# Adaptive layer norm block on one core: weight tables with pair tables on GpSimd, whole chunks behind chosen units, and the second attention loop in plain order

## The chip, the core and the metric

The kernel runs on one core of one Trainium2 chip. The metric is the device time of one execution in microseconds (us), of the whole program on that core; the time is the median of several executions. TensorE (PE) multiplies, VectorE (DVE) and ScalarE (ACT) do elementwise work, GpSimd (POOL) does elementwise work and issues a few DMAs, SyncE (SP) issues most DMAs. Each engine runs its own instructions in order and waits on semaphores.

## What is computed

```python
x = L0_attn_X                                   # (2, 2048, 512), f32
sa, ca, ga, sb, cb, gb = (silu(c) @ wmod)       # per batch, 512 each; ga, gb at least 0.25 in size
h = layernorm(x) * (1 + ca) + sa
Q = relu(rope_rotate(h @ W_Q))                  # rope on the first 64 features
H = tanh(Q + hh_b)
out = group_norm(H, 32 groups) * gn_weight + gn_bias
x = x + ga * swapaxes(out, -2, -1).reshape(2, 2048, 512)
h = layernorm(x) * (1 + cb) + sb
w = lut[idx]                                    # gate, up: (1376, 512), down: (512, 1376), 16 values
x = x + gb * ((silu(h @ w_gate.T) * (h @ w_up.T)) @ w_down.T)
```

## The kernel before

The 4096 rows are worked in eight blocks of 512 (`BLK`), four per batch. Every product is made of three half precision products (`SPLIT`: high by high, high by low, low by high), so each operand exists as a high part and a rest ("hi" and "lo"). A matmul instruction is 128x512.

The program runs in this order: attention of batch 0 (four blocks) with the first weight tables beside it; then four feed forward groups g = 0 to 3, each of two blocks (`S` = 2, index s). A group has 11 steps j of gate and up (22 units, u = 2j + s; a unit is 24 matmuls), of which the last is short (`gate_up_last`), and then `down` (8 products of 33 matmuls). Attention of batch 1 is woven into the gate/up units of g = 1.

**The weight tables.** The weights are 33 chunks (`NCH`) of 128x512: 22 for gate and up and 11 for down. The first 22 (`SUMMED`) are made by matmuls before the feed forward stage. The 11 down chunks are made during the gate/up units of g = 0, from the indices of a chunk, as a selection over 16 table values by the four bits of an index: ACT makes 8 pair tables (`pair_tables`: for each pair of values, one of the two by the lowest bit, `low_bit`); DVE makes three masks and then selects 8 to 4, 4 to 2, 2 to 1 with 7 `copy_predicated` (`select`), and casts the result to the high part (L871); POOL subtracts it to get the rest (`table_lo`). `w_built` counts finished chunks. Two sets of pair tables alternate (`pairs`, in `work` and in `R`), and the masks lie in `xa`.

In this stage each unit also has, for its own result: `silu` on ACT, `hidden` on DVE (reads PSUM), `hid_hi` on ACT, and the rest of hid on POOL (L466). PE may start unit u when hidden(u - 2) is done, since two pairs of PSUM banks alternate. Before the change DVE does half a chunk behind each hidden: `build_first` (masks, low_bit of the next chunk, first level of selection) behind odd units and `build_second` (two levels and the cast) behind even ones, and ACT does four of the eight pair tables in each unit. ACT's order in a unit is hid_hi(u), silu(u + 1), pair tables.

`down` waits for its tables chunk by chunk (L1221 to L1222), only in its first product. The load of the next rows into `xa` waits for all tables (SP, `w_built` of `NCH`), as `xa` holds the masks; the statistics on DVE and `norm` on ACT follow it, and PE transposes these rows between the second and the third down product.

**The second attention loop (g = 1).** A turn q handles one attention block and four gate/up units. PE: `project` (tiles 0 to 3; a tile waits till DVE has taken the last but one), two units, `transpose_x` of the next block, two units, `transpose_g`. `transpose_g` writes the four transposed pieces k to two banks, so pieces 2 and 3 wait for `residual` of pieces 0 and 1 on DVE. The order written out before the change puts tile 0 of the next projection, or `gate_up_last` in the last turn, between pieces 0, 1 and pieces 2, 3. On DVE `residual` is split likewise, with units' `hid_lo` and `hidden` between. When all four pieces are added, SP stores the block (L397) and, behind that in its queue, loads the next block into `xa` (L249).

Of the kernel before, what the change touches and what calls it, by code (L numbers as in the profile page):

```python
# [56 lines left out]
SUMMED = AHEAD * NB + 6  # L57
V, HALF, Q4 = LUT // 2, P // 2, P // 4
# [37 lines left out]
def build(nc, x, wq, hh_b, gn_w, gn_b, lut, idx, c_t, wmod, cos, sin, out):  # L96
# [6 lines left out]
    with ExitStack() as ctx:  # L103
# [113 lines left out]
        bit_ready = sem("bit_ready"); w_hi = sem("w_hi");  # L217
# [7 lines left out]


# [182 lines left out]
        def _(pool):  # L409
# [27 lines left out]

            def table_lo(w, par):
# [23 lines left out]

            for u in range(S * J):
# [20 lines left out]
        def _(act):  # L484
# [71 lines left out]
            def pair_tables(w, par, part):  # L556

                if part == 0:
                    act.wait_ge(bit_ready, w - SUMMED + 1)
                    act.wait_ge(w_built, w - 1 if w > SUMMED + 1 else SUMMED - 1)  # L560
                for g in range(4 * part, 4 * part + 4):
                    ins = nc.scalar.activation(pairs[par][g], bit[par], ACT.Identity,
                                               bias=lutS[:, 2 * g:2 * g + 1], scale=lutD[:, g:g + 1])
                if part == 1:
                    ins.then_inc(pairs_ready, 1)
# [159 lines left out]
        def _(dve):  # L725
# [94 lines left out]
            def residual(n, r, to=(), ks=range(K)):  # L820

                dve.wait_ge(rows_added[r], 16 * (n // 2 + 1))
                for k in ks:
# [24 lines left out]
            def select(g, level):  # L848

                span = 1 << level  # L850
                alone()
                for at in range(0, 8, 2 * span):
                    ins = v.copy_predicated(g[at], mask[level], g[at + span])
                step(ins)

            def build_first(w, par):
# [4 lines left out]
                if w + 1 < NCH:  # L861
# [3 lines left out]
                select(pairs[par], 0)  # L865

            def build_second(w, par):

                select(pairs[par], 1)
                select(pairs[par], 2)  # L870
                v.tensor_scalar(W[0][:, bass.ds(w * BLK, BLK)], pairs[par][0], 1.0, None, ALU.mult) \  # L871
# [540 lines left out]
```

## Time and profile before

| what | value |
|---|---|
| median of three executions | 1020.22 us (1019.86 to 1024.31) |
| the profiled execution | 1024.31 us, span 1022.5 us |
| PE busy | 929.9 us, 91% |
| DVE busy | 605.7 us, 59% |
| ACT busy | 430.9 us, 42% |
| POOL busy | 142.9 us, 14% |
| chain that ended last, by engine | PE 68%, DVE 17%, issue 5%, ACT 5%, DMA 3%, POOL 1% |
| mean granted clock of PE | 0.965 |

The span goes from the first to the last instruction in the profile. A busy share is a mean over stages with different limits, so it does not say what a change in one stage is worth. The chain is followed back from the last instruction, at each step to what released it. In a timeline row the bracket at the end is the idle time of the engine ahead of the row and what ended it; rows of one kind in a row are merged (x4). An instruction can start before the one ahead has ended, so lengths add up to a little more than the distance of starts.

### The profile page before, as it was taken

Reading aid. Unit: us, or ns where it says so; the run is one execution under the profiler, and the core shown is the slowest. Engines: PE = TensorE matmul, PEld = TensorE weight load, DVE = VectorE, ACT = ScalarE, POOL = GpSimd, SP = SyncE. Lnnn points to the kernel's source line nnn. Section 1 sums busy time; section 2 is a strip of 40 time slices with the busy share of each in tenths; the row PEclk is TensorE's granted clock in tenths of the full one; section 3 lists DMA queues with packets and bytes.
Section 4 is the critical chain, followed back from the end, with each engine's and each line's share of the span. In section 5 each row is a group of like instructions: output and inputs, shape, how many; then the busy total and the mean of one; then the engine's idle time right before and its main releaser. Section 6 shows DMA issues by size and latency. Waiting matters only on the chain.

```text
span 1022.5 us, 12879 instructions
## 1 busy us (share of the span) xinstructions
PE 929.9 (91%) x4364; PEld 435.0 (43%) x4364; DVE 605.7 (59%) x1375; ACT 430.9 (42%) x652; POOL 142.9 (14%) x131
## 2 busy tenths in 40 slices
PE   5569678868999989999999998999999999999998
PEld 1234334333444434444444444444444444444443
DVE  5799989995899973238988863412223432222312
ACT  3375847478777732255256223222223331222200
POOL 3311202032233321121022001010000110000000
PEclk9789788989999999999999998999999999999999
DMA  8658366721001032241523305140000203000001
GB/s 280 186 123 227 83 205 167 244 63 31 21 21 31 11 124 83 72 142 34 164 51 114 83 27 200 40 146 0 0 0 1 72 31 103 0 0 0 7 35 42
DMA packets 33738, 83.44 MB, mean 82 GB/s; under 512 B 2848, under 2 KB 2976, under 8 KB 30624
## 3 DMA queue, kind: packets, MB, share of 16 engines
q1 hardware_dynamic: 32544, 74.54, 22.1%
q0 software_dynamic: 1152, 8.39, 4.4%
q8 instruction: 21, 0.34, 0.1%
q14 instruction: 21, 0.17, 0.1%
HBM read 64.04 MB, written 18.87 MB: 81 GB/s over the span
## 4 chain that ended last, share of the span: by engine, by line
PE 68%; DVE 17%; issue 5%; ACT 5%; DMA 3%; POOL 1%; SPq 0%; DVEq 0%; ACTq 0%
PE ps L1187 34%; PE ps L1223 22%; DVE hid L840 4%; PE ps L1154 4%; DMA xa<-x_dram 3%; PE ps L1176 2%; DVE st L759 2%; PE ps L1142 2%; PE ps L1199 2%; DVE R L826 1%; POOL work L436 1%; ACT h L500 1%; ACT xa L490 1%; PE ps L1234 1%; DVE gs L747 1%
## 5 line engine op out<-in xcount | busy, mean ns | idle before, releaser
L1187 PE MATMUL ps<-h,w_all 128*128 128x512 f16 x1920 | 418.2, 380 | 3.3 <-ACT w_all L552 2.5
L1187 PEld LDWEIGHTS ps<-h,w_all 128*128 (+1 forms) x1920 | 188.1, 98 | 230.8 <-ACT w_all L552 3.0
L1223 PE MATMUL ps<-w_all,hid 128*128 128x512 f16 x1056 | 231.9, 382 | 0.4 <-DVE w_all L1069 0.4
L1223 PEld LDWEIGHTS ps<-w_all,hid 128*128 128x128 f16 x1056 | 103.9, 98 | 125.5 <-issue 3.8
L879 DVE SCALAR_TENSOR_TENSOR hd<-ps,col,sg 128x512 f32<-128x512 f32 x80 | 59.9, 749 | 129.1 <-ACT sg L522 128.7
L522 ACT ACTIVATE sg<-ps,col 128x512 f32<-128x512 f32 x80 | 54.7, 684 | 173.4 <-PE ps L1187 173.0
L904 DVE SCALAR_TENSOR_TENSOR hd<-ps,col,gbB 128x512 f32<-128x512 f32 x32 | 24.0, 751 | 145.2 <-PE ps L1223 144.8
L1154 PE MATMUL ps<-WQ,work 128*128 128x512 f16 x384 | 87.0, 385 | 14.4 <-POOL work L436 11.2
L490 ACT ACTIVATE xa<-xa,ln_sb 128x512 f32<-128x512 f32 x60 | 43.9, 803 | 123.1 <-DVE ln_sb L769 123.1
L1176 PE MATMUL ps<-hid,w_all 128*128 128x512 f16 x352 | 85.5, 403 | 9.6 <-DVE hid L840 8.6
L537 ACT ACTIVATE hid<-hd 128x512 f16<-128x512 f32 (+1 forms) x88 | 54.8, 626 | 88.0 <-DVE hd L879 69.5
L840 DVE TENSOR_SCALAR hid<-hid 128x1024 f16<-128x1024 f16 x176 | 78.7, 503 | 6.1 <-PE ps L1176 6.1
L436 POOL TENSOR_TENSOR h<-h,h 128x512 f16<-128x512 f32 x32 | 37.6, 1194 | 316.7 <-ACT h L507 316.7
L1142 PE MATMUL ps<-ident,xa 128*128 128x128 f32 x240 | 37.8, 311 | 42.7 <-ACT h L500 25.8
L897 DVE TENSOR_TENSOR hid<-hd,hid 128x512 f32 (+1 forms) x66 | 45.3, 691 | 47.4 <-ACT hid L537 47.4
L436 POOL TENSOR_TENSOR work<-h,work 128x512 f16<-128x512 f32 x32 | 44.4, 1405 | 205.8 <-ACT work L507 198.3
L500 ACT ACTIVATE h<-ps,vec 128x512 f32<-128x512 f32 x64 | 47.9, 775 | 38.7 <-PE ps L1142 21.0
L1154 PEld LDWEIGHTS ps<-WQ,work 128*128 128x128 f16 x384 | 37.5, 99 | 60.2 <-issue 13.3
L1176 PEld LDWEIGHTS ps<-hid,w_all 128*128 128x128 f16 x352 | 36.1, 104 | 56.7 <-issue 10.3
L552 ACT ACTIVATE w_all<-ps 64x512 f16<-64x512 f32 x88 | 51.9, 590 | 12.3 <-PE ps L1176 11.4
L1142 PEld LDWEIGHTS ps<-ident,xa 128*128 128x128 f32 x240 | 31.5, 159 | 50.7 <-ACT h L500 28.6
L759 DVE BATCH_NORM_STATS2 st<-xa 128x6 f32<-128x512 f32 x60 | 37.0, 680 | 11.8 <-DMA xa<-x_dram 11.8
(113 smaller groups left out, 765.6 us busy)
## 6 DMA issues: line engine op xcount, KB each, us to landing
R<-x_dram SPq DMA_DIRECT2D x16, 1024.0 KB, 6.9
xa<-x_dram SPq DMA_DIRECT2D x14, 1024.0 KB, 5.7
hid<-idx_dram SPq DMA_DIRECT2D x44, 256.0 KB, 5.7
R<-bias_dram POOLq DMA_DIRECT2D x8, 1024.0 KB, 8.7
out_dram<-R SPq DMA_DIRECT2D x32, 256.0 KB, 2.2
x_dram<-R SPq DMA_DIRECT2D x7, 1024.0 KB, 5.1
w_all<-wmod_dram SPq DMA_DIRECT2D x6, 1024.0 KB, 12.7
h<-idx_dram SPq DMA_DIRECT2D x11, 256.0 KB, 2.6
```

The lines of the kernel that those rows point to most:

```text
L436: nc.gpsimd.tensor_tensor(lo[:, k], h32[:, k % 2], hi[:, k], ALU.subtract).then_inc(lo_ready, 1)
L500: nc.scalar.activation(h32[:, k % 2], bank(banks[k % len(banks)]), ACT.Identity, bias=vec[:, shift, k, b:b + 1], scale=vec[:, scale, k, b: ...
L522: nc.scalar.activation(sg[:, s], bank(GU[2 * s]), ACT.Silu, scale=c_is).then_inc(silu_ready, 1)
L537: nc.scalar.activation(hid[0][:, bass.ds((j * S + s) * BLK, BLK)], hd[:, s], ACT.Copy) \
L759: ins = v.bn_stats(st[:, a], x_[:, a])
L840: ins = v.tensor_scalar(onehot[par][:, v_], idx16[par], float(v_), None, ALU.is_equal)
L879: v.scalar_tensor_tensor(hd[:, s], bank(GU[2 * s + 1]), c_kappa, sg[:, s], ALU.mult, ALU.mult) \
L1142: ins = nc.tensor.transpose(bank(banks[k % len(banks)])[:, a * P:(a + 1) * P], x_[:, a, k * P:(k + 1) * P], ident[:])
L1154: ins = nc.tensor.matmul(bank(QY[a % 2]), hq[hp][:, k, a * P:(a + 1) * P], WQ[wp][:, k], start=(k == 0 and i == 0), stop=(k == K - 1 and i ...
L1176: ins = nc.tensor.matmul(bank(GU[2 * par + half]), diag[:, v_], onehot[par][:, v_, half], start=v_ == 0, stop=v_ == V - 1)
L1187: ins = nc.tensor.matmul(bank(GU[2 * s + t]), W[wp][:, bass.ds(at, P)], h2[hp][:, s, k], start=(k == 0 and i == 0), stop=(k == K - 1 and i ...
L1223: ins = nc.tensor.matmul(bank(QY[par]), hid[hp][:, bass.ds(at, P)], W[wp][:, w_at:w_at + BLK], start=(j == 0 and i == 0), stop=(j == J - 1 ...
```

## The change

It has three parts. The pair tables 0 and 1 of each down chunk move from ACT to POOL (`some_pairs`, `POOL_PAIRS` = 2), in chunk w + 1's case just ahead of `table_lo` of chunk w. A whole chunk on DVE (`build_chunk`) and a whole set of pair tables on ACT stand behind the units of `SELECT_AFTER` = 0, 1, 3, 5, 7, 8, 10, 12, 14, 15, 17, in place of halves behind each unit; silu(0) comes ahead of the first set. PE waits once for all tables ahead of the down stage of g = 0, and not in `down`. In the second attention loop `project`, `transpose_g` and `residual` are whole again.

```diff
+POOL_PAIRS = 2
+        SELECT_AFTER = [u * 7 // 4 for u in range(NCH - SUMMED)]
@@ gpsimd
+            def some_pairs(w, par):
+                pool.wait_ge(bit_ready, w - SUMMED + 1)
+                pool.wait_ge(w_built, w - 1)
+                for g in range(POOL_PAIRS):
+                    ins = nc.gpsimd.tensor_scalar(pairs[par][g], bit[par], lutD[:, g:g + 1],
+                                                  lutS[:, 2 * g:2 * g + 1], ALU.mult, ALU.add)
+                ins.then_inc(pool_pairs, 1)
...
+            pool.wait_ge(gt_ready, K * NB)
+            pool.wait_ge(x2_rest, 16 * (K - 2))
+            some_pairs(SUMMED, SUMMED % 2)
+            w = SUMMED
             for u in range(S * J):
...
-                w = SUMMED + (u + 1) // 2
-                if u % 2 == 0:
+                if u in SELECT_AFTER and w + 1 < NCH:
+                    some_pairs(w + 1, (w + 1) % 2)
+                if u in SELECT_AFTER:
                     table_lo(w, w % 2)
+                    w += 1
@@ scalar
-            def pair_tables(w, par, part):
-
-                if part == 0:
-                    act.wait_ge(bit_ready, w - SUMMED + 1)
-                    act.wait_ge(w_built, w - 1 if w > SUMMED + 1 else SUMMED - 1)
-                for g in range(4 * part, 4 * part + 4):
+            def pair_tables(w, par):
+
+                act.wait_ge(bit_ready, w - SUMMED + 1)
+                act.wait_ge(w_built, w - 1)
+                for g in range(POOL_PAIRS, 8):
...
-            for part in range(2):
-                pair_tables(SUMMED, SUMMED % 2, part)
             silu(0, 0, 0)
-            pair_tables(SUMMED + 1, (SUMMED + 1) % 2, 0)
+            pair_tables(SUMMED, SUMMED % 2)
+            w = SUMMED + 1
             for u in range(S * J):
                 hid_hi(0, u // S, u % S)
...
-                w = SUMMED + 1 + (u + 1) // 2
-                if w < NCH:
-                    pair_tables(w, w % 2, 1 - u % 2)
+                if u in SELECT_AFTER and w < NCH:
+                    pair_tables(w, w % 2)
+                    w += 1
@@ vector
-            def build_first(w, par):
+            def build_chunk(w, par, more=True):
...
+                dve.wait_ge(pool_pairs, w - SUMMED + 1)
+                g = pairs[par]
+                for level, span in ((0, 1), (1, 2), (2, 4)):
+                    alone()
+                    for at in range(0, 8, 2 * span):
+                        ins = v.copy_predicated(g[at], mask[level], g[at + span])
+                    step(ins)
+                v.tensor_scalar(W[0][:, bass.ds(w * BLK, BLK)], g[0], 1.0, None, ALU.mult).then_inc(w_hi, 1)
...
-                w = SUMMED + (u + 1) // 2
-                if w < NCH:
-                    (build_second, build_first)[u % 2](w, w % 2)
+                if u in SELECT_AFTER:
+                    build_chunk(w, w % 2, w + 1 < NCH)
+                    w += 1
...
-                        attn_hidden(q, 2)
-                        residual(n, half, ks=range(2))
-                        attn_lo(q, 2)
+                        attn_hidden(q, 2); attn_lo(q, 2)
+                        residual(n, half)
                         attn_hidden(q, 3); attn_lo(q, 3)
-                        residual(n, half, ks=range(2, K))
@@ tensor
-                    if first and g == s == 0:
-                        pe.wait_ge(w_built, NCH + 1 if j == J - 1 else 2 * J + j + 1)
...
                     gate_up_last(g)
+                    pe.wait_ge(w_built, NCH + 1)
...
-                    project(NB, LN_A[NB], A * S * g, (0,))
-
                     def attn_block(q, last):
-                        project(n, m, A * S * g, range(1, A))
+                        project(n, m, A * S * g)
...
-                        transpose_g(n, m if last else m + 1, halves=(0,))
-                        if last:
-                            gate_up_last(g)
-                        else:
-                            project(n + 1, m + 1, A * S * g, (0,))
-                        transpose_g(n, m if last else m + 1, halves=(1,))
+                        transpose_g(n, m if last else m + 1)
...
                     attn_block(NB - 1, True)
+                    gate_up_last(g)
```

DVE in the first gate/up stage, chunk 23, before (L879 hidden, L859 masks, L846 low_bit, L853 selection, L871 cast):

```order
L879 SCALAR_TENSOR_TENSOR hd<-ps,col,sg 128x512
L859 TENSOR_SCALAR xa<-h 128x512 x3
L846 TENSOR_SCALAR sq<-h 128x512
L732 MEMSET col 128x1
L853 COPY_PREDICATED R<-xa,R 128x512 x4
L879 SCALAR_TENSOR_TENSOR hd<-ps,col,sg 128x512
L732 MEMSET col 128x1
L853 COPY_PREDICATED R<-xa,R 128x512 x2
L732 MEMSET col 128x1
L853 COPY_PREDICATED R<-xa,R 128x512
L871 TENSOR_SCALAR w_all<-R 128x512
```

And now (L886 hidden, L866 masks, L861 low_bit, L877 selection, L879 cast):

```order
L886 SCALAR_TENSOR_TENSOR hd<-ps,col,sg 128x512
L866 TENSOR_SCALAR xa<-h 128x512 x3
L861 TENSOR_SCALAR sq<-h 128x512
L747 MEMSET col 128x1
L877 COPY_PREDICATED R<-xa,R 128x512 x4
L747 MEMSET col 128x1
L877 COPY_PREDICATED R<-xa,R 128x512 x2
L747 MEMSET col 128x1
L877 COPY_PREDICATED R<-xa,R 128x512
L879 TENSOR_SCALAR w_all<-R 128x512
L886 SCALAR_TENSOR_TENSOR hd<-ps,col,sg 128x512 x2
```

The hidden that stood between the first level and the other two now stands behind the cast, and where a unit has no chunk two hiddens follow each other.

POOL in the same stage, before (L442 table_lo, L466 the rest of hid):

```order
L442 TENSOR_TENSOR w_all<-R,w_all 128x512
L466 TENSOR_TENSOR hid<-hd,hid 128x512 x2
L442 TENSOR_TENSOR w_all<-work,w_all 128x512
L466 TENSOR_TENSOR hid<-hd,hid 128x512 x2
L442 TENSOR_TENSOR w_all<-R,w_all 128x512
```

And now (L454 table_lo, L482 the rest of hid, L446 the pair tables of the next chunk):

```order
L482 TENSOR_TENSOR hid<-hd,hid 128x512
L446 TENSOR_SCALAR work<-sq,lutD,lutS 128x512 x2
L454 TENSOR_TENSOR w_all<-R,w_all 128x512
L482 TENSOR_TENSOR hid<-hd,hid 128x512 x2
L446 TENSOR_SCALAR R<-sq,lutD,lutS 128x512 x2
L454 TENSOR_TENSOR w_all<-work,w_all 128x512
```

Two instructions per chunk are new, ahead of the table_lo of the chunk before.

DVE at the end of a turn of the second attention loop, before (L817 end of group_scale, L897 hid_lo, L879 hidden, L826 residual, L784 rope of the next turn):

```order
L817 TENSOR_TENSOR work<-work,gs 128x2048
L897 TENSOR_TENSOR hid<-hd,hid 128x512 x2
L879 SCALAR_TENSOR_TENSOR hd<-ps,col,sg 128x512
L826 SCALAR_TENSOR_TENSOR R<-ps,gnw,R 128x512 x2
L897 TENSOR_TENSOR hid<-hd,hid 128x512
L879 SCALAR_TENSOR_TENSOR hd<-ps,col,sg 128x512
L897 TENSOR_TENSOR hid<-hd,hid 128x512
L826 SCALAR_TENSOR_TENSOR R<-ps,gnw,R 128x512 x2
```

And now (L832, L904, L886, L841):

```order
L832 TENSOR_TENSOR work<-work,gs 128x2048
L904 TENSOR_TENSOR hid<-hd,hid 128x512 x2
L886 SCALAR_TENSOR_TENSOR hd<-ps,col,sg 128x512
L904 TENSOR_TENSOR hid<-hd,hid 128x512
L841 SCALAR_TENSOR_TENSOR R<-ps,gnw,R 128x512 x4
L886 SCALAR_TENSOR_TENSOR hd<-ps,col,sg 128x512
L904 TENSOR_TENSOR hid<-hd,hid 128x512
```

The four residuals stand together, one hid_lo later than the first two stood and one hidden and one hid_lo earlier than the last two.

## Rows read from the trace of the kernel before

**Rows 1.** windows: stretch, us; busy PE, PEld, DVE, ACT, POOL; granted clock, DMA share, GB/s

```profile
344.80:355.20 10.40, 10.40 (x50) 4.72 (x49) 10.29 (x18) 8.08 (x13) 3.58 (x3) 1.00 0.00 0
```

**Rows 2.** timeline of DVE, 343 to 354: start, length, engine, line, operation, out and in

```profile
343.60 0.75 DVE L879 SCALAR_TENSOR_TENSOR hd<-ps,col,sg 128x512 f32<-128x512 f32 x1
...
347.75 0.75 DVE L879 SCALAR_TENSOR_TENSOR hd<-ps,col,sg 128x512 f32<-128x512 f32 x1
348.42 1.61 DVE L859 TENSOR_SCALAR xa<-h 128x512 int32<-128x512 int32 x3
...
350.34 3.56 DVE L853 COPY_PREDICATED R<-xa,R 128x512 f32<-128x512 int32 x4
353.94 0.75 DVE L879 SCALAR_TENSOR_TENSOR hd<-ps,col,sg 128x512 f32<-128x512 f32 x1
```

**Rows 3.** timeline of POOL, same stretch

```profile
345.62 1.16 POOL L466 TENSOR_TENSOR hid<-hd,hid 128x512 f16<-128x512 f32 x1 [3.92 <-ACT hid L537]
347.92 1.16 POOL L442 TENSOR_TENSOR w_all<-work,w_all 128x512 f16<-128x512 f32 x1 [1.14 <-DVE w_all L871]
```

**Rows 4.** the copies and masks by line: shortest, median and longest in ns

```profile
L853 DVE COPY_PREDICATED work<-xa,work x42: 723/741/1723, 257.4 to 368.4; 128x512 f32<-128x512 int32 x42
...
L859 DVE TENSOR_SCALAR xa<-h x33: 412/414/946, 247.0 to 360.0; 128x512 int32<-128x512 int32 x33
```

**Rows 5.** timeline of ACT, same stretch

```profile
344.93 0.61 ACT L537 ACTIVATE hid<-hd 128x512 f16<-128x512 f32 x1
346.70 0.69 ACT L522 ACTIVATE sg<-ps,col 128x512 f32<-128x512 f32 x1 [1.16 <-PE ps L1187]
347.29 2.92 ACT L562 ACTIVATE R<-sq,lutS,lutD 128x512 f32<-128x512 int32 x4
```

**Rows 6.** timeline of POOL and DVE at 217, ahead of the stage

```profile
217.14 3.02 POOL L430 TENSOR_SCALAR hid<-hid,shift 128x1024 f16<-128x1024 int32 x1 [7.48 <-DVE hid L840]
...
217.37 0.90 DVE L769 SCALAR_TENSOR_TENSOR ln_sb<-mv,ln_sb 128x4 f32<-128x4 f32 x1
```

**Rows 7.** timeline of ACT, the first silu

```profile
258.64 0.69 ACT L522 ACTIVATE sg<-ps,col 128x512 f32<-128x512 f32 x1 [1.36 <-PE ps L1187]
```

**Rows 8.** timeline of PE and DVE, start of the down stage

```profile
364.86 6.64 PE L1223 MATMUL ps<-w_all,hid 128*128 128x512 f16 x30
371.92 7.93 PE L1223 MATMUL ps<-w_all,hid 128*128 128x512 f16 x36 [0.42 <-DVE w_all L1069]
...
375.58 2.47 DVE L759 BATCH_NORM_STATS2 st<-xa 128x6 f32<-128x512 f32 x4 [3.81 <-DMA xa<-x_dram]
```

**Rows 9.** the chain that ended last, in order of time: start, length, what

```profile
383.91 2.71 PE ps L1142 x16
...
631.68 29.74 PE ps L1223 x132
661.42 1.75 PE ps L1142 x16
...
677.41 103.60 PE ps L1187 x480
```

**Rows 10.** timeline of DVE and PE, one turn of the second attention loop

```profile
505.63 2.47 DVE L759 BATCH_NORM_STATS2 st<-xa 128x6 f32<-128x512 f32 x4 [0.82 <-DMA xa<-x_dram]
...
525.79 2.29 DVE L817 TENSOR_TENSOR work<-work,gs 128x2048 f32<-128x2048 f32 x1
...
529.86 1.40 DVE L826 SCALAR_TENSOR_TENSOR R<-ps,gnw,R 128x512 f32<-128x512 f32 x2
...
543.01 2.47 DVE L759 BATCH_NORM_STATS2 st<-xa 128x6 f32<-128x512 f32 x4 [0.80 <-DMA xa<-x_dram]
...
529.26 2.75 PE L1154 MATMUL ps<-WQ,work 128*128 128x512 f16 x12
```

**Rows 11.** timeline of PE, last transposes of that loop and those of the next rows

```profile
608.69 1.04 PE L1166 MATMUL ps<-ident,work 128*128 128x128 f32 x8
...
628.03 3.65 PE L1142 MATMUL ps<-ident,xa 128*128 128x128 f32 x16 [4.06 <-issue]
```

More of the change, by code:

```diff
@@ L216, in build @@
         bias_rows_ready = sem("bias_rows_ready"); bias_out = sem("bias_out"); rows_added = [sem("rows_added0"), sem("rows_added1")]
-        bit_ready = sem("bit_ready"); w_hi = sem("w_hi");
+        bit_ready = sem("bit_ready"); w_hi = sem("w_hi"); pool_pairs = sem("pool_pairs")
         pairs_ready = sem("pairs_ready"); w_built = sem("w_built")
@@ L554, in summed_out @@
                 ins.then_inc(w_built, 1)
-            def pair_tables(w, par, part):
-                if part == 0:
-                    act.wait_ge(bit_ready, w - SUMMED + 1)
-                    act.wait_ge(w_built, w - 1 if w > SUMMED + 1 else SUMMED - 1)
-                for g in range(4 * part, 4 * part + 4):
+            def pair_tables(w, par):
+                act.wait_ge(bit_ready, w - SUMMED + 1)
+                act.wait_ge(w_built, w - 1)
+                for g in range(POOL_PAIRS, 8):
                     ins = nc.scalar.activation(pairs[par][g], bit[par], ACT.Identity,
                                                bias=lutS[:, 2 * g:2 * g + 1], scale=lutD[:, g:g + 1])
-                if part == 1:
-                    ins.then_inc(pairs_ready, 1)
+                ins.then_inc(pairs_ready, 1)
             act.wait_ge(const_in, 80)
@@ L818, in group_scale, with residual @@
                  .then_inc(g_ready, 1)
-            def residual(n, r, to=(), ks=range(K)):
+            def residual(n, r, to=()):
                 dve.wait_ge(rows_added[r], 16 * (n // 2 + 1))
-                for k in ks:
+                for k in range(K):
                     Rk = R[r][:, k * C:(k + 1) * C]
@@ L846, in low_bit @@
                 v.tensor_scalar(bit[par], idx_sel[par], 1, None, ALU.bitwise_and).then_inc(bit_ready, 1)
[L848 to L854, printed above, removed]
-            def build_first(w, par):
+            def build_chunk(w, par, more=True):
                 for i in range(3):
@@ L860, in build_first @@
                 ins.then_inc(idx_used, 1)
-                if w + 1 < NCH:
+                if more:
                     low_bit(w + 1, 1 - par)
@@ L864, in build_first @@
                 dve.wait_ge(pairs_ready, w - SUMMED + 1)
[L865 to L871, printed above, removed]
-                 .then_inc(w_hi, 1)
+                dve.wait_ge(pool_pairs, w - SUMMED + 1)
[6 more added lines that the diff above has]
+                v.tensor_scalar(W[0][:, bass.ds(w * BLK, BLK)], g[0], 1.0, None, ALU.mult).then_inc(w_hi, 1)
             def hidden(g, j, s):
@@ L1057, in _ @@
             low_bit(SUMMED, SUMMED % 2)
-            build_first(SUMMED, SUMMED % 2)
+            w = SUMMED
             for u in range(S * J):
@@ L1144, in transpose_x, with project @@
                     ins.then_inc(xt_ready, 1)
-            def project(n, m, y_before, tiles=range(A)):
+            def project(n, m, y_before):
                 pe.wait_ge(lo_ready, K * (m + 1))
                 reach(pe, o_ready, y_before)
-                for a in tiles:
+                for a in range(A):
                     reach(pe, q_taken, A * n + max(a - 1, 0))
@@ L1156, in project, with transpose_g @@
                     ins.then_inc(q_ready, 1)
-            def transpose_g(n, m, halves=(0, 1)):
+            def transpose_g(n, m):
                 pe.wait_ge(g_ready, n + 1)
                 pe.wait_ge(h32_ready, K * (m + 1))
-                for k in (2 * h + i for h in halves for i in range(2)):
+                for k in range(K):
                     if k >= 2:
```

## The prediction

> **What bounds the kernel now.** I read the page first, then the chain that ended last, then the two stages that the diff touches in a view by windows and in the timeline. Times are microseconds; H(u) is the end of hidden(u) on VectorE (DVE). On the page TensorE (PE) is busy for 91% of the span, and two thirds of the chain are its lines; but the chain leaves it in both stages that change. In the first gate/up stage (252 to 365) PE does not wait, yet DVE is the engine without slack: 10.29 busy in a window of 10.40, ScalarE (ACT) 8.08, GpSimd (POOL) 3.58 [rows 1]. One table of weights costs DVE a period of 10.34, from one hidden at 343.60 to the next but one at 353.94 [rows 2]; two PE units are 2 x 5.18 = 10.36, because 480 matmuls take 103.60, or 0.216 each [rows 9]. DVE and PE run neck and neck.
>
> The second thing to see is how POOL holds DVE. A copy_predicated takes 0.741 alone and at worst 1.723; a mask 0.414 and at worst 0.946 [rows 4]. The long ones lie where a POOL instruction of 1.16 runs [rows 2, 3]; a third one meets the four copies of 3.56. So a POOL instruction that meets such a DVE instruction costs it 0.97. A hidden, which reads PSUM, keeps its 0.75 beside a POOL instruction (347.75 beside 347.92). DVE's own work for a table is then 10.34 - 2 x 0.67 for the hiddens - (0.97 + 0.97 + 0.53) for three POOL instructions = 6.5.
>
> The Trainium skill ("SBUF — State Buffer", "Who interferes with whom") states that the port pair shared by DVE and GpSimd is an exclusive lock, and that the second to issue waits fully. By that rule every further GpSimd instruction is paid by DVE, against this change; the held copies agree.
>
> **The change in the first gate/up stage.** Added to POOL: two pair tables for each of 11 chunks, 22 tensor_scalar instructions. Taken from ACT: the same 22, at 2.92 / 4 = 0.73 [rows 5], 16.1 in all, from an engine with 2.3 to spare in 10.4: worth nothing. No row shows this form on POOL. The nearest is POOL's tensor_scalar over 1024 columns at 3.02, which held a DVE instruction of 0.16 for 0.90 [rows 6] and later another by about as much: half of it is 1.5 long with one hold of 0.8. I take 0.8 for each. The ends are 0 (as the hidden shows) and 1.5 (held for the full length).
>
> The Trainium skill ("GPSIMD Engine Reference", "4.1 Engine selection") calls one-input work on GpSimd roughly line rate. An estimate from it is 512 columns in about 0.5, and the forecast below would lose some 6; the measured 3.02 for 1024 columns speaks against it.
>
> Moved: DVE's two half steps per chunk, one behind each hidden, become one whole chunk behind the hiddens u = 0, 1, 3, 5, 7, 8, 10, 12, 14, 15, 17. The waits added with it: POOL waits for low_bit of the next chunk (DVE gives it some 1.5 into a chunk) and for w_built two chunks back (given at the end of the chunk before), with table_lo and the next lo queued behind; DVE waits for POOL's pairs, with the next hidden behind. Both are met early, since pairs of chunk w + 1 are made during chunk w, so I price them at nothing; a pair that came late would delay the chunk by as much.
> Two things follow.
> First, during a chunk POOL runs one lo of hid and two pair tables: D = 6.5 + 0.97 + 2 x 0.8 = 9.1. The table_lo of the chunk falls beside the next hidden, except where chunks follow each other (three times), +0.5 each.
> Second, where a unit has no chunk (seven: 2, 4, 6, 9, 11, 13, 16), DVE has nothing to do while ACT makes hid_hi(u) and silu(u+1): 0.61 + 0.69 [rows 5] + 0.75 for the next hidden and gaps = 2.1. Before, half a chunk covered this round trip.
>
> The walk: silu(0) starts at 258.64 [rows 7], hidden(0) ends at 260.1. ACT now does silu(0) ahead of the first six pairs (before, all eight were made at 251.5), so these end at 259.3 + 4.4 = 263.7; copies and cast 5.1 and holds 2.6 end the chunk at 271.4, H(1) = 272.1. Behind this chunk stand hidden(1) and so PE's unit 3, which was free at 269.0. Then H(18) = 272.1 + 10 x (9.1 + 0.7) + 3 x 0.5 + 7 x 2.1 = 386.3. PE needs 17 x 5.2 for these units, less than the 114 that DVE takes, so it waits for DVE about once in two units. Then units 20 and 21 on PE (5.4 and 2.6), and behind unit 20 in a line silu_last 1.4, hidden_last 1.5, hid_hi 0.6, silu_last 1.4, hidden_last 1.5, memset 0.6: the memset ends at 398.8.
>
> The wait for all tables now stands ahead of the first down product. Behind it on PE is the whole down stage. Before, PE began at 364.86, stopped for 0.42 at the last table, and went on at 371.92 [rows 8]; it then stood 4.06 for the normalised rows, to 383.91 [rows 9], because their load waits for the last table too (stats at 375.58). Now down starts at 398.8, and 66 x 0.216 = 14.25 later, at 413.1, come the transposes; stats to norm (375.58 to 383.91 = 8.3, now from 398.8) is done by then. So the early wait alone costs little, its 4.5 of idle PE taking the place of the old 4.06. Term: 413.1 - 383.9 = **+29.2**. It falls or rises by 22 for each 1.0 in the hold of a pair.
>
> **The change in the second attention loop.** Before, PE puts tile 0 of the next projection (2.6 at 529.26) between the two halves of transpose_g, and DVE splits the residual (first half at 529.86) [rows 10]. One turn is 37.38 (505.63 to 543.01), and it is a ring: residual, store and load of xa, stats, group_scale, residual. Now, from tile 0 at X: tile 2 ends at X + 7.8, rope and center 2.8, stats at X + 10.6, group_scale ends 22.45 later (505.63 to 525.79 + 2.29) at X + 33.1; PE's four tiles, four units and transposes reach transpose_g at X + 34.4. Three lo and a hidden with its hid_hi bring the first residual to X + 36.3, two residuals and the last transposes the next tile 0 to X + 38.2. That is +0.8 in three turns, +2.4, and uncovered transposes in the last block +1.1: **+3.5**.
> Gained: in the last block the residual is no longer behind gate_up_last (before, the last transposes came at 608.69 [rows 11]), so rows are stored and loaded some 5 earlier and the 4.06 in front of 628.03 goes: **-4.0**. The clock comes back too: after that idle time 16 transposes took 3.65 [rows 11] against 1.75 [rows 9], and the 132 down products behind them 29.74, where 132 x 0.216 is 28.5: **-3.1**. At 383.91 the same cost (2.71) only moves to the down start. Sum of this part -3.6.
>
> **Sum.** +29.2 - 3.6 = +25.6. The profiled execution took 1024.31 (span 1022.5 and 1.8 around it), which gives 1049.9; it was the slowest of three, 4.1 above their median of 1020.22, so I forecast 1020.2 + 25.6 = **1046**. With pair holds of 0 or 1.5 it is 1028 or 1061.
>
> **Rivals.**
> 1. No change. Pair tables on POOL hold nobody, and the lo of hid slips into the gaps that DVE now has: D = 6.5, H(18) = 357.7 by the same walk (with H(1) = 269.5 and 7.2 a chunk), down 28.6 earlier than above, +0.6, minus 3.6 of the loop: 1017. For it: ACT is relieved. Against it: nearly every copy that met POOL here was held.
> 2. Faster. The loop is ruled by its ring of loads, not by PE. The residual without hidden and lo in its middle ends 1.1 earlier each turn, so -3.3 in place of +3.5, with -7.1 behind it: -10.4, hence 1010 with free tables. It decides only if the tables cost under 5, that is D below 6.9. For it: the chain runs through that ring today. Against it: PE now waits for two residuals before tile 0.
> 3. Much slower. PE's clock. After 4 of idle it ran at half its rate (1.2 instead of 2.4 GHz) for a while (3.65 for 1.75). If each wait for DVE does this, two units go from 10.4 towards 20.8 while DVE's cycle is 11.9; at a mean of 0.75 they take 13.8, +1.9 in nine cycles, +17: 1063. Against it: fewer waits keep the clock up, so it limits itself, and PE has about 1.5 of slack a cycle.
>
> **Chances.** Forecast with its own range 1028 to 1061: 0.80. No change 0.06, faster 0.04, much slower 0.10. Half a per cent, 5, is about what a measurement can tell from no change. Faster 0.04, same 0.06, slower 0.90. The range for all: 1029 to 1062.
>
> **What would show it.** In the first gate/up stage: POOL's pairs near 1.5 each, copies of 1.7 three to a chunk; a chunk of 9.1; hiddens 2.1 apart without a chunk; PE waiting for hidden, 1 to 5 at a time; the last memset near 399 and an idle PE of 4 to 5 ahead of down, none ahead of the transposes behind it. In the loop: a turn of 38.2; no wait near 628 plus the shift. I am wrong if pairs hold less than 0.3 (then D is near 8), if hidden does not fall behind PE, or if the clock in that stage is well under 1.

## The result and the profile after

The changed kernel took 1047.38 us (median of four, 1045.36 to 1050.66), the kernel before 1020.38 (four, 1019.86 to 1024.31): a ratio of 1.026 with a 95% interval of 1.0223 to 1.0297, slower. The forecast was 1046 and a range of 1029 to 1062. The sum came out by luck: two of its terms did not, one too large by 7 and one too small by 6, and they hid each other. All times below are microseconds.

The page of the changed kernel: span, busy time by engine, the chain by engine.

```profile
span 1044.9 us, 12874 instructions
...
PE 944.1 (90%) x4364; PEld 435.5 (42%) x4364; DVE 600.9 (58%) x1375; ACT 416.6 (40%) x630; POOL 175.9 (17%) x153
...
PE 65%; DVE 19%; issue 7%; ACT 6%; DMA 2%; POOL 1%; SPq 0%; DVEq 0%; ACTq 0%
```

POOL has 33 us more, ACT 14 less, PE 14 more though its instructions are the same (a part of them ran at the lower clock: mean 0.957, before 0.965). DVE is busy for 5 less. The chain has 19% DVE and 7% issue in place of 17% and 5%.

TensorE's timeline in the first gate/up stage of the changed kernel; the bracket is its idle time ahead of the row. The first of the two fences is the kernel before, 480 matmuls without a wait.

```profile
251.57 105.46 PE L1187 MATMUL ps<-h,w_all 128*128 128x512 f16 x480 [2.49 <-ACT w_all L552]
```

```profile
249.49 17.30 PE L1192 MATMUL ps<-h,w_all 128*128 128x512 f16 x72 [2.49 <-ACT w_all L570]
269.09 7.04 PE L1192 MATMUL ps<-h,w_all 128*128 128x512 f16 x24 [2.30 <-DVE hd L886]
278.64 10.53 PE L1192 MATMUL ps<-h,w_all 128*128 128x512 f16 x48 [2.51 <-DVE hd L886]
289.71 10.53 PE L1192 MATMUL ps<-h,w_all 128*128 128x512 f16 x48 [0.54 <-DVE hd L886]
...
321.21 22.46 PE L1192 MATMUL ps<-h,w_all 128*128 128x512 f16 x96 [4.04 <-DVE hd L886]
...
364.67 12.22 PE L1192 MATMUL ps<-h,w_all 128*128 128x512 f16 x48 [4.19 <-DVE hd L886]
...
389.61 15.92 PE L1226 MATMUL ps<-w_all,hid 128*128 128x512 f16 x66 [4.73 <-DVE w_all L1076]
```

PE now waits for hidden on DVE nine times. Behind a lone chunk the wait is 0.5 (289.71); where two chunks follow each other it is 4.0 to 4.2 (321.21, 364.67), and 2.3 to 2.5 at the first pair. Behind most of the long waits the matmuls are slow for a while: 48 took 12.22 at 364.67 and 10.53 at 289.71. Behind the last wait, the one ahead of down, the granted clock is half of full, the level of 1.2 GHz (columns as in [rows 1]):

```profile
389.60:392.00 2.40, 2.39 (x6) 0.87 (x7) 2.40 (x4) 0.00 (x0) 1.15 (x1) 0.50 0.00 0
```

The last row of the timeline is the start of down, which waited 4.73 for the memset of the last table.

VectorE and GpSimd during one chunk of the changed kernel (chunk 24, behind hidden(3)):

```profile
279.84 0.75 DVE L886 SCALAR_TENSOR_TENSOR hd<-ps,col,sg 128x512 f32<-128x512 f32 x1 [1.34 <-ACT sg L540]
...
281.51 1.38 DVE L861 TENSOR_SCALAR sq<-h 128x512 int32<-128x512 int32 x1
...
283.43 3.59 DVE L877 COPY_PREDICATED work<-xa,work 128x512 f32<-128x512 int32 x4
...
288.82 0.74 DVE L886 SCALAR_TENSOR_TENSOR hd<-ps,col,sg 128x512 f32<-128x512 f32 x1
...
281.33 1.27 POOL L482 TENSOR_TENSOR hid<-hd,hid 128x512 f16<-128x512 f32 x1 [0.94 <-ACT hid L555]
282.99 3.44 POOL L446 TENSOR_SCALAR R<-sq,lutD,lutS 128x512 f32<-128x512 int32 x2 [0.39 <-DVE sq L861]
```

From one hidden to the next is 8.98. low_bit took 1.38 in place of 0.41 beside the lo of hid, as forecast. The two pair tables of POOL took 3.44 together while the copies ran, and the first four copies 3.59 (2.78 where POOL makes no pairs, in an experiment below). So two pair tables cost DVE 0.8, not 1.6. Each side holds the other: ahead of the stage, with DVE idle, POOL's first two took 1.52.

```profile
246.19 1.52 POOL L446 TENSOR_SCALAR work<-sq,lutD,lutS 128x512 f32<-128x512 int32 x2 [6.92 <-ACT w_all L570]
```

Beside the last chunk POOL makes no pairs and DVE no low_bit:

```profile
365.87 0.75 DVE L886 SCALAR_TENSOR_TENSOR hd<-ps,col,sg 128x512 f32<-128x512 f32 x1 [1.34 <-ACT sg L540]
...
373.61 0.74 DVE L886 SCALAR_TENSOR_TENSOR hd<-ps,col,sg 128x512 f32<-128x512 f32 x1
```

It took 7.74, which is 8.98 less 0.41 for low_bit and 0.8 for the two pair tables.

The chain behind the stage, start, length and what:

```profile
405.53 1.75 PE ps L1147 x16
```

These transposes come right behind 66 down products that took 15.92 (14.41 at full clock, 639.22 below). The wait of 4.06 that stood ahead of them at 383.91 [rows 8, 9] is gone. The stage, from the first unit to these transposes, took 156.0 (249.49 to 405.53); before, 132.3 (251.57 to 383.91).

The second attention loop, TensorE, first the tiles 0 and the start of down in the kernel before:

```profile
457.13 10.53 PE L1154 MATMUL ps<-WQ,work 128*128 128x512 f16 x48 [0.76 <-POOL work L436]
...
491.87 2.75 PE L1154 MATMUL ps<-WQ,work 128*128 128x512 f16 x12
...
566.63 2.75 PE L1154 MATMUL ps<-WQ,work 128*128 128x512 f16 x12
...
609.56 14.41 PE L1223 MATMUL ps<-w_all,hid 128*128 128x512 f16 x66
```

And now:

```profile
477.06 10.53 PE L1159 MATMUL ps<-WQ,work 128*128 128x512 f16 x48 [0.84 <-POOL work L439]
...
514.58 1.51 PE L1171 MATMUL ps<-ident,work 128*128 128x128 f32 x8 [2.62 <-DVE R L841]
515.92 12.03 PE L1159 MATMUL ps<-WQ,work 128*128 128x512 f16 x48
...
556.26 12.22 PE L1159 MATMUL ps<-WQ,work 128*128 128x512 f16 x48
...
596.61 10.52 PE L1159 MATMUL ps<-WQ,work 128*128 128x512 f16 x48
...
639.22 14.41 PE L1226 MATMUL ps<-w_all,hid 128*128 128x512 f16 x66
653.47 1.91 PE L1147 MATMUL ps<-ident,xa 128*128 128x128 f32 x16
```

A turn is 38.86 from the first tile 0 to the next (477.06 to 515.92), then 40.34 and 40.35. Before, it was 34.74 for the first turn (457.13 to 491.87), whose own tile 0 did not stand between two halves, and 37.4 for the next two [rows 10]. In each turn PE stands 2.62 between the two halves of transpose_g, for the residual. Behind it the 48 matmuls of project took 12.03 and 12.22; the last time, 10.52. The transposes of the next rows (653.47) follow the down products at once, and take 1.91 where they took 3.65 [rows 11].

### The profile page after: what moved, and what is told of

Its sections match the earlier page's. It is cut to its first block, busy times and chain, and to the rows that moved or that the text cites. A ratio compares the mean times of both kernels' runs of the same rounds, so it can differ in the third digit from the quotient of the medians.

```text
span 1044.9 us, 12874 instructions
## 1 busy us (share of the span) xinstructions
PE 944.1 (90%) x4364; PEld 435.5 (42%) x4364; DVE 600.9 (58%) x1375; ACT 416.6 (40%) x630; POOL 175.9 (17%) x153
## 4 chain that ended last, share of the span: by engine, by line
PE 65%; DVE 19%; issue 7%; ACT 6%; DMA 2%; POOL 1%; SPq 0%; DVEq 0%; ACTq 0%
PE ps L1192 28%; PE ps L1226 22%; PE ps L1159 7%; DVE hid L855 4%; PE ps L1181 2%; DVE R L877 2%; PE ps L1204 2%; PE ps L1147 2%; DVE st L774 1%; DVE hd L886 1%; ACT R L579 1%; DMA xa<-x_dram 1%; DVE xa L866 1%; ACT h L518 1%; PE ps L1211 1%
## 5 line engine op out<-in xcount | busy, mean ns | idle before, releaser
L1192 PE MATMUL ps<-h,w_all 128*128 128x512 f16 x1920 | 424.6, 383 | 18.9 <-DVE hd L886 16.4
L886 DVE SCALAR_TENSOR_TENSOR hd<-ps,col,sg 128x512 f32<-128x512 f32 x80 | 59.8, 748 | 154.5 <-ACT sg L540 154.5
L1181 PE MATMUL ps<-hid,w_all 128*128 128x512 f16 x352 | 90.2, 420 | 7.9 <-DVE hid L855 6.9
L1159 PE MATMUL ps<-WQ,work 128*128 128x512 f16 x384 | 89.8, 396 | 6.7 <-POOL work L439 6.7
L439 POOL TENSOR_TENSOR work<-h,work 128x512 f16<-128x512 f32 x32 | 41.4, 1310 | 210.8 <-ACT work L525 203.9
L904 DVE TENSOR_TENSOR hid<-hd,hid 128x512 f32 (+1 forms) x66 | 45.3, 691 | 50.2 <-ACT hid L555 50.2
L1181 PEld LDWEIGHTS ps<-hid,w_all 128*128 128x128 f16 x352 | 37.4, 107 | 59.0 <-issue 17.4
L529 ACT ACTIVATE work<-work,col 128x512 f32<-128x512 f32 x32 | 23.0, 719 | 43.5 <-DVE work L805 43.2
```

Of the source, the lines that this page charges most:

```text
L439: nc.gpsimd.tensor_tensor(lo[:, k], h32[:, k % 2], hi[:, k], ALU.subtract).then_inc(lo_ready, 1)
L886: v.scalar_tensor_tensor(hd[:, s], bank(GU[2 * s + 1]), c_kappa, sg[:, s], ALU.mult, ALU.mult) \
L1159: ins = nc.tensor.matmul(bank(QY[a % 2]), hq[hp][:, k, a * P:(a + 1) * P], WQ[wp][:, k], start=(k == 0 and i == 0), stop=(k == K - 1 and i ...
L1181: ins = nc.tensor.matmul(bank(GU[2 * par + half]), diag[:, v_], onehot[par][:, v_, half], start=v_ == 0, stop=v_ == V - 1)
L1192: ins = nc.tensor.matmul(bank(GU[2 * s + t]), W[wp][:, bass.ds(at, P)], h2[hp][:, s, k], start=(k == 0 and i == 0), stop=(k == K - 1 and i ...
```

## The experiments

Each kernel ran beside the kernel before on the same chip (medians 1021.1, 1022.1 and 1020.7 in the three sets).

**The two halves of the change apart.** tables_only has the loop as before:

```diff
-                        transpose_g(n, m if last else m + 1)
+                        transpose_g(n, m if last else m + 1, halves=(0,))
+                        if last:
+                            gate_up_last(g)
+                        else:
+                            project(n + 1, m + 1, A * S * g, (0,))
+                        transpose_g(n, m if last else m + 1, halves=(1,))
...
-                        attn_hidden(q, 2); attn_lo(q, 2)
-                        residual(n, half)
+                        attn_hidden(q, 2)
+                        residual(n, half, ks=range(2))
+                        attn_lo(q, 2)
```

> The changed kernel with the second attention loop as it was before (tile 0 ahead, transposes and residual in halves), so only the table stage and the wait ahead of down are changed. From the two profiles I put the table stage with its wait at +23.7 us up to the first transposes behind down, and -1.8 for the clock behind them: about +22, so 1042 against 1020, with the first transposes behind down at about 405 as in the changed kernel. Rival: the table stage carries the whole loss, 1047, and the loop nothing.

Measured 1044.18, ratio 1.0232 (1.0208 to 1.0257): +23.1, near the +22 that was expected. loop_only is the opposite edit in the kernel before:

> The kernel before with only the second attention loop changed. The two profiles give +9.7 us from the loop's start to the start of its down stage, -4.1 for the wait ahead of the transposes that is gone and -3.1 for the clock behind it: +2.5, so 1023. Each turn 40.2 against 37.4, with a wait of 2.6 in transpose_g and PE at its lower clock just behind it. By my prediction (a turn of 38.2) it would be 1017; by the rival of a ring of loads that gets shorter, 1010.

Measured 1025.54, ratio 1.0059 (1.0038 to 1.008): +4.4 by the medians, +6.0 by the ratio, more than the +2.5 that was expected. The two together are 27.5 to 29, and the whole change cost 27.0: they add up. The loop, which I had put at -3.6, is a loss. Its turns, from the timeline of TensorE:

```profile
454.97 10.53 PE L1152 MATMUL ps<-WQ,work 128*128 128x512 f16 x48 [0.85 <-POOL work L436]
...
492.48 1.97 PE L1164 MATMUL ps<-ident,work 128*128 128x128 f32 x8 [2.62 <-DVE R L826]
494.24 11.05 PE L1152 MATMUL ps<-WQ,work 128*128 128x512 f16 x48
...
533.84 11.72 PE L1152 MATMUL ps<-WQ,work 128*128 128x512 f16 x48
...
573.70 12.21 PE L1152 MATMUL ps<-WQ,work 128*128 128x512 f16 x48
```

The turns are 39.27, 39.60 and 39.86. The wait of 2.62 is the same three times; the tiles behind it took 11.05, 11.72 and 12.21, and the eight transposes between wait and tiles 1.97 and 1.31 in the first and the last of these three places. What the lower clock costs thus varies, and part of it falls on the transposes.

**The wait ahead of down alone.** In the kernel before:

```diff
-                    if first and g == s == 0:
-                        pe.wait_ge(w_built, NCH + 1 if j == J - 1 else 2 * J + j + 1)
...
                     gate_up_last(g)
+                    pe.wait_ge(w_built, NCH + 1)
```

> The kernel before with only the wait for all tables moved ahead of the first down product. The last memset ended near 371.8 and PE was free at 364.9, so PE idles 7 us, runs the first down products partly at its lower clock (+1.7), and meets rows that are normalised by then: transposes at 387.7 in place of 383.9, less 1.9 of clock behind them: +2, so 1022. Rival: idle time ahead of down is lost as it stands, +7, 1027.

```profile
367.18 16.34 PE L1221 MATMUL ps<-w_all,hid 128*128 128x512 f16 x66 [6.57 <-DVE w_all L1069]
383.35 1.91 PE L1142 MATMUL ps<-ident,xa 128*128 128x128 f32 x16
```

Measured 1021.72, ratio 1.0013 (0.9993 to 1.0033): no difference that can be measured. PE stood 6.57, lost 1.9 more behind it (16.34 for 66, where such a row is 14.41 at full clock) and then met rows that were ready. A wait that takes the place of another costs the difference, as the walk had it.

**Who makes the pairs.** POOL_PAIRS = 0 in the changed kernel, without `some_pairs` and its wait:

> The changed kernel with all eight pair tables on ACT, the rest as changed. If the pair tables on POOL hold DVE by 0.4 us each (a chunk took 8.3 in the profile, 7.5 without them), the eleven chunks give back about 9 us: 1038. By the hold of 0.8 that I predicted it would give back 18: 1029. If whole chunks behind units cost what they cost whoever makes the pairs, nothing: 1047.

Measured 1040.68, ratio 1.0199 (1.0164 to 1.0234): 6.7 less than the changed kernel. VectorE during one chunk, and ScalarE ahead of it:

```profile
290.60 0.75 DVE L881 SCALAR_TENSOR_TENSOR hd<-ps,col,sg 128x512 f32<-128x512 f32 x1 [2.80 <-ACT sg L536]
...
294.20 2.78 DVE L872 COPY_PREDICATED R<-xa,R 128x512 f32<-128x512 int32 x4
...
298.76 0.74 DVE L881 SCALAR_TENSOR_TENSOR hd<-ps,col,sg 128x512 f32<-128x512 f32 x1
...
283.67 5.74 ACT L575 ACTIVATE R<-sq,lutS,lutD 128x512 f32<-128x512 int32 x8
```

From hidden to hidden 8.16, four copies 2.78. Against 8.98 above, two pair tables cost 0.8: 0.4 each. POOL makes pairs beside ten of the eleven chunks, so 10 x 0.8 = 8 could come back. Not all of it does, as ACT is now late: hidden at 290.60 waits 2.80 for a silu that stands behind eight pair tables of 5.74, themselves behind a silu that waited 2.77 for PE. Where a trip without a chunk was 2.09, two are now 3.5, and the first chunk takes 11.85 in place of 11.02. ACT's relief, which the prediction put at nothing, was worth some 3 once chunks were whole.

Against the kernel before, pairs_on_act is still +19.6. Less the +4.4 of the loop, some 15 of the stage's loss is left where POOL makes no pairs: it belongs to the whole chunks and their places.

**Pairs on POOL without whole chunks.** The kernel before, with pair tables 0 and 1 made by POOL and half a chunk behind every hidden:

```diff
-                for g in range(4 * part, 4 * part + 4):
+                for g in range(max(4 * part, POOL_PAIRS), 4 * part + 4):
...
                 if u % 2 == 0:
+                    if w + 1 < NCH:
+                        some_pairs(w + 1, (w + 1) % 2)
                     table_lo(w, w % 2)
```

> The kernel before (half steps behind every unit, wait per chunk) with pair tables 0 and 1 of each chunk on POOL. DVE had a period of 10.36 for a chunk, all busy; two holds of 0.4 make it 11.2, so the last table comes 9 us later and PE waits for DVE: +7, so 1028. If pairs on POOL cost only in whole chunks (where they meet the copies back to back): 1021. By the hold of 0.8 that I predicted: +16, 1037.

```profile
248.17 64.02 PE L1203 MATMUL ps<-h,w_all 128*128 128x512 f16 x288 [2.49 <-ACT w_all L567]
...
323.44 10.53 PE L1203 MATMUL ps<-h,w_all 128*128 128x512 f16 x48 [0.47 <-DVE hd L895]
334.44 10.53 PE L1203 MATMUL ps<-h,w_all 128*128 128x512 f16 x48 [0.47 <-DVE hd L895]
```

Measured 1025.71, ratio 1.0038 (1.002 to 1.0057): +3.6 by the medians, between the two expectations. The cycle of two units becomes 10.99 (323.44 to 334.44), 0.6 over the 10.36 of before. But PE first has 64 us without a wait: DVE falls behind by 0.6 a chunk, and only after six chunks, some 4 us, is hidden late for PE. My +7 charged the hold from the first chunk.

**The round trip of 2.1.** ACT's order in the changed kernel altered, so that a silu is always one unit ahead:

```diff
             pair_tables(SUMMED, SUMMED % 2)
+            silu(0, 0, 1)
...
                 hid_hi(0, u // S, u % S)
-                if u + 1 < S * (J - 1):
-                    silu(0, (u + 1) // S, (u + 1) % S)
                 if u in SELECT_AFTER and w < NCH:
                     pair_tables(w, w % 2)
                     w += 1
+                if u + 2 < S * (J - 1):
+                    silu(0, (u + 2) // S, (u + 2) % S)
```

> The changed kernel with ACT's order alone altered: silu(u + 2) stands behind the pair tables of unit u, ahead of hid_hi(u + 1), so that DVE can do hidden(u + 2) right behind hidden(u + 1) where a unit has no chunk. If the exposed round trip of 2.1 us at seven units is a cost of its own, hidden follows at 0.7 there, seven times 1.4 = 10 us go: 1037. If DVE is bound by its chunks and the round trip only fills time in which PE would be waited for, the time stays at 1047.

```profile
292.51 0.75 DVE L887 SCALAR_TENSOR_TENSOR hd<-ps,col,sg 128x512 f32<-128x512 f32 x1 [4.57 <-ACT sg L540]
...
302.37 1.39 DVE L887 SCALAR_TENSOR_TENSOR hd<-ps,col,sg 128x512 f32<-128x512 f32 x2
...
323.14 23.44 PE L1193 MATMUL ps<-h,w_all 128*128 128x512 f16 x96 [4.19 <-DVE hd L887]
```

Measured 1049.37, ratio 1.0259 (1.0242 to 1.0276): nothing gained. Five of the seven round trips do go (two hiddens in one row, as at 302.37). The other two grow to 5.3: there hidden waits 4.57 for a silu whose unit PE has just ended, as PE could not start earlier behind two chunks in a row, and PE's long waits are still there (4.19 at 323.14). Some chunks also grow, as from 292.51 to 302.37: 9.86 where 8.97 was usual. So the trips were no cost that could be taken away by itself, with the chunks where they are.

**Chunks behind each other.** One line in the changed kernel:

```diff
-        SELECT_AFTER = [u * 7 // 4 for u in range(NCH - SUMMED)]
+        SELECT_AFTER = [2 * u for u in range(NCH - SUMMED)]
```

> The changed kernel with a chunk behind the units 0, 2, 4, ..., 20 in place of 0, 1, 3, 5, 7, 8, ...: whole chunks and pairs on POOL as before, but no two chunks behind each other. In the profile of the changed kernel PE stands 2.3 and 2.5 us at the first pair of chunks and 4.0 and 4.2 at the two later ones, but 0.5 at a lone chunk. If the chunks behind each other are what makes PE late, PE stands 0.7 at each of ten units (a cycle of 11.06 against 10.36), no long wait and no lower clock, and the last table, though it comes later, ends the stage some 5 us earlier: 1042. If only DVE's sum and the time of the last table count, the three more round trips of 2.1 cost 4 to 6 us: 1052.

```profile
272.34 10.53 PE L1192 MATMUL ps<-h,w_all 128*128 128x512 f16 x48 [2.30 <-DVE hd L886]
...
371.80 2.76 PE L1204 MATMUL ps<-h,w_all 128*128 128x512 f16 x12 [0.40 <-DVE hd L886]
384.83 15.43 PE L1226 MATMUL ps<-w_all,hid 128*128 128x512 f16 x58 [10.26 <-DVE w_all L1076]
```

Measured 1038.25, ratio 1.0166 (1.0138 to 1.0193): 9 less than the changed kernel, more than expected. All waits in the units but the first are 0.4 to 0.5. The last table comes late, and PE stands 10.26 ahead of down, yet the stage is shorter: the units take 13 less (from the first at 252.64 to 371.80 + 2.76 it is 122; in the changed kernel 249.49 to 384.88, 135).

The run changes two things at once: no chunk stands behind another, and nine chunks and not eleven stand ahead of hidden(18). DVE's own sum gives the difference: two chunks of 9.0 and three times 0.5 less, two trips of 2.1 more, is 15 less up to hidden(18), and 14.8 was measured (101.5 from hidden(0), in the changed kernel 116.3). From there to the start of down it is 7 more. By that sum the gain comes from chunks that now run beside PE's last units. Whether chunks in a row cost more than DVE's time for them, this run doesn't tell, and no run has both these places and silu ahead.

**The loop: PE's wait or DVE's order.** The changed kernel with tile 0 between the halves of transpose_g again, the residual still whole:

```diff
-                        transpose_g(n, m if last else m + 1)
+                        transpose_g(n, m if last else m + 1, halves=(0,))
+                        if not last:
+                            project(n + 1, m + 1, A * S * g, (0,))
+                        transpose_g(n, m if last else m + 1, halves=(1,))
```

> The changed kernel with tile 0 of the next projection put back between the halves of transpose_g (not in the last turn), the residual still whole. If the loop loses by PE's wait of 2.6 us in transpose_g and the lower clock behind it, both go: a turn of about 37 in place of 40.2, and -7 to -10 us: 1039. If the loop loses by DVE's order (the residual whole), tile 0 in front of it changes nothing: 1047.

```profile
511.99 2.75 PE L1159 MATMUL ps<-WQ,work 128*128 128x512 f16 x12
...
549.84 2.75 PE L1159 MATMUL ps<-WQ,work 128*128 128x512 f16 x12
```

Measured 1043.52, ratio 1.0212 (1.0194 to 1.0231): 3.9 less than the changed kernel, and not 7 to 10. The profile, of the fastest of the four executions (1040.94), shows the loop 6 shorter (477.26 to 633.43, against 477.06 to 639.22). A turn is 37.85 (511.99 to 549.84), no wait of 2.62, all tiles at full clock. The 0.5 that is left over the 37.38 of before goes with the whole residual. This kernel takes away the wait and the lower clock together; what each is worth by itself no run tells.

**The last turn alone, in the kernel before.** What the change gains, without what it loses:

```diff
                         transpose_g(n, m if last else m + 1, halves=(0,))
-                        if last:
-                            gate_up_last(g)
-                        else:
+                        if not last:
                             project(n + 1, m + 1, A * S * g, (0,))
                         transpose_g(n, m if last else m + 1, halves=(1,))
+                        if last:
+                            gate_up_last(g)
```

> The kernel before with one thing of the change: in the last turn of the second attention loop transpose_g is whole and gate_up_last comes behind it. The rows are stored some 6 us earlier, the 4.1 of waiting ahead of the transposes near 628 goes and the 3.1 of lower clock behind it, against 1 for uncovered transposes: -6, so 1015 against 1021. Rival: the wait only moves (PE idles in transpose_g, or the load is late for another reason): 1021.

```profile
608.38 14.41 PE L1223 MATMUL ps<-w_all,hid 128*128 128x512 f16 x66
622.63 1.91 PE L1142 MATMUL ps<-ident,xa 128*128 128x128 f32 x16
```

Measured 1016.97, ratio 0.995 (0.9932 to 0.9969), and in a second set:

> The same kernel as last_whole, measured again beside the next one: -5 us against the kernel before.

1015.01, ratio 0.994 (0.992 to 0.996). PE stands 0.58 for the residual at 599.33, and the transposes at 622.63 follow the down products without the wait of 4.06 [rows 11].

**Less work on POOL.** On top of that, in the first gate/up stage:

```diff
-                pool.wait_ge(hid_hi_ready, u + 1)
-                nc.gpsimd.tensor_tensor(hid[1][:, at:at + BLK], hd[:, u % S], hid[0][:, at:at + BLK],
-                                        ALU.subtract).then_inc(hid_ready, 1)
...
                 if w < NCH:
                     (build_second, build_first)[u % 2](w, w % 2)
+                hid_lo(0, u // S, u % S)
```

> last_whole, and in the first gate/up stage the rest of hid is made by DVE itself (0.69 us, two per chunk) in place of POOL, whose instruction held DVE's copies by 0.97 each. If holds are what fills DVE there, DVE's period for a chunk falls by about 0.6 (2 x (0.97 - 0.65)) below PE's 10.36, the last table comes some 6 us earlier, when PE is done with its units, and the wait of 4 us ahead of the transposes behind down goes with the lower clock behind it: -6 against last_whole, 1011. If holds are only waits that would be spent otherwise, DVE gets 1.3 more work per chunk and the stage 10 us or more longer: 1027.

```profile
328.40:338.80 10.40, 10.40 (x50) 4.72 (x49) 9.13 (x20) 8.09 (x14) 1.54 (x1) 1.00 0.07 25
...
368.47 7.93 PE L1218 MATMUL ps<-w_all,hid 128*128 128x512 f16 x36 [1.05 <-DVE w_all L1064]
378.97 1.94 PE L1137 MATMUL ps<-ident,xa 128*128 128x128 f32 x16 [2.56 <-issue]
```

Measured 1012.05, ratio 0.992 (0.9895 to 0.9945): the fastest of all, 8.6 below the kernel before, and by the medians 3 below last_whole, half of what was expected (the six runs of each overlap, 1009.33 to 1015.7 and 1013.76 to 1015.35, so this step of 3 is less sure). DVE is busy 9.13 in 10.4 where it was 10.29 [rows 1], with 20 instructions for 18. The last table still comes 1.05 too late for PE, since DVE now waits for ACT: between 262 and 355, 6.1 for pair tables and 3.6 for silu. So 2.56 of the wait ahead of the transposes is left. The 16 transposes behind it took 1.94; in last_whole_again they waited 4.21 and took 3.65.

## Why the prediction was right, and where not

- **DVE bound the stage, POOL holds it.** Right. DVE's own 6.5 and 0.97 for the lo of hid: the chunk without pairs on POOL took 8.16 - 0.67 = 7.5, as the walk has it.
- **The hold of a pair table, 0.8 each.** Too large; 0.4 was measured (8.98 against 8.16). The row that it was read from was an instruction of twice the columns, with an f16 output in place of f32, that ran against an instruction of DVE that had to wait for it. Against back to back copies the waiting is shared: POOL's own instruction grows from 0.76 to 1.2 or 2.3. The Trainium skill ("GPSIMD Engine Reference", "4.1 Engine selection") has one-input work on GpSimd at roughly line rate; the estimate of 0.5 from it, which I set aside, is nearer to the 0.76 that the instruction took alone than my 1.5.
- **2.1 for a unit without a chunk, +0.5 for a chunk behind a chunk.** Measured 2.09, but for one of 2.83, and 9.47 - 8.97 = 0.5. Their sum is how the walk found H(18), which came 116.3 after H(0) where 126.2 was forecast. Of these 9.9, 20 holds that are 0.4 smaller are 7.8. The walk charged 22: beside the last chunk POOL makes no pairs and DVE no low_bit, another 2.0. That the trips are a loss which could be had back alone was not shown: silu_ahead removed five and won nothing.
- **ACT's relief, worth nothing.** Right for the kernel before, where ACT had slack; with whole chunks pairs_on_act has some 3 for it.
- **PE's wait about once in two units, slack 1.5 a cycle.** Right in number, nine waits in sixteen units; 0.5 behind a lone chunk and 4.2 behind two in a row. Up to H(18) the walk through DVE alone was enough. Behind it PE counted, and I left it out: units 18 and 19 had waited 4.19 and took 12.22, so silu(19) waited 1.92 for PE and the first silu of the last step 3.10. From H(18) to the last memset were 15.2, not 12.5.
- **The early wait costs little.** Right: 4.73 of idle PE where 4.5 was forecast, and wait_only within its noise.
- **Stage, +29.2 with no change in the clock's cost.** Measured 156.0 - 132.3 = +23.7, and 1.8 came back behind it, where 16 transposes and 132 products no longer follow a wait: +21.9. The miss of 7.3 in its parts: 9.9 less up to H(18) and 2.7 more from there to the memset. The clock's cost did move as forecast: 1.7 more in the 66 down products (15.92 for 14.25) against the 1.8. tables_only, whose loop is the old one, has +23.1.
- **The loop's +3.5.** Failed: from tile 0 (477.06, before 457.13) to the first down product (639.22, before 609.56) it is 162.2 against 152.4, +9.8. Of the miss of 6.3, three turns of 38.86 at full clock for my 38.2 are 2.0, and the lower clock is 3.0, as two turns were 40.34 and 40.35. I foresaw PE's wait in transpose_g, but let the tiles behind it run at full rate; they took up to 1.7 more. Another 2.6 is my price for the loop before: I took three turns of 37.38 = 112.1, but the first was 34.74 and the three 109.5. The last turn, 42.6 now and 42.9 before, gave 1.4 back against my +1.1. In the part on the first stage the clock was a rival; in the loop, where it acted too, I had not asked.
- **-4.0 and -3.1 behind the loop.** Right: no wait, 1.75 and 28.5 for transposes and down products.
- **Sum.** The two misses, -7 in the stage and +6 in the loop, cancel. The forecast of 1046 came out by that luck and not by its terms. By the two traces the terms are 21.9 + 9.8 - 7.1 = 24.6, less 2.1 that the profiled execution of before had lost ahead of the stage (251.57 against 249.49), which is, to 0.1, the 22.4 between the spans. The medians are 27.0 apart; of the 4.1 by which that execution was slow, 2.1 are found and the rest isn't.
- **Rivals.** The free tables fell (DVE was held), the ring of loads that gets shorter fell (the turn got longer). The clock as the bound of the first stage fell in that form: behind three of the four long waits in the units it cost 1.6 to 1.7 (7.04 for 5.35, 22.46 for 20.88, 12.22 for 10.53), and nothing behind the short ones or the one of 2.51. The one trip of 2.83 on DVE is where unit 12 came late from PE, behind such a wait.

## What to carry to other kernels

When an engine without slack is relieved by work on GpSimd, count what that work takes from VectorE through the held instructions, and read it from a run where the two meet, not from an instruction on its own. Spread piece work so that as little of it as possible lies ahead of the results that TensorE waits for: here a whole chunk behind every second unit had PE waiting 0.5 a chunk, and a denser row, with chunks behind each other, up to 4.2. And where a change gives TensorE a new wait of the size seen here, 2.3 us and more, ask what the matmuls behind it take at the lower clock, as well as the wait.

## What the runs showed of the hardware

- The hold goes both ways. POOL's tensor_scalar of 128x512 took 0.76 with DVE idle and up to 2.3 beside copy_predicated; a copy beside it took 1.16 in place of 0.73. The Trainium skill ("SBUF — State Buffer", "Who interferes with whom") has an exclusive lock on the shared port pair, held by the first to issue for its whole instruction. That both sides wait agrees with it. The sizes do not follow from it simply: DVE lost 0.4 to an instruction that takes 0.76 alone, and POOL's grew by up to 1.5, more than one copy of 0.73. How the lock passes between them no run shows.
- TensorE's clock behind a wait. In the changed kernel, behind 2.3 to 4.7 of waiting the granted clock was at the level of 1.2 GHz for a part of the next instructions in most cases (tiles of 12.03 and 12.22 for 10.52, 22.46 for 20.88), and in two cases it was not, with the same kind of wait (278.64, 596.61). The length of the wait alone does not tell which: in tables_only 4.2 cost 2.9 (23.76 for 20.88), and in pairs_on_act 3.23 and 3.37 cost nothing (20.89 and 10.53). Behind waits of 0.5 it stayed at the level of 2.4 GHz.
